# A graph-attention, linear-attention and expert kernel: the node stage's transfers regrouped, pair 1's query split moved ahead of the pair loop

## The chip, the cores and the metric

The kernel runs on one core of one Trainium2 chip. The metric is device time in microseconds (us), lower is better. A core has five instruction streams: TensorE (PE, with its weight loads as PEld), VectorE (DVE), ScalarE (ACT), GpSimd (POOL) and SyncE (SP, which here only issues transfers). Sixteen DMA engines serve the core.

## The reference

6250 nodes of 256 channels. A layer norm, then two branches added to `x`, then a top-1 mixture of eight experts, also added:

```python
xn = _layernorm(x, axis=-1)
# graph branch: one head-softmax weight per node, taken from two nodes' numbers
xt = jnp.matmul(x, weight).reshape(-1, heads, out_ch)
alpha_l = jnp.einsum('ehd,hd->eh', xt[row], attn_l)
alpha_r = jnp.einsum('ehd,hd->eh', xt[col], attn_r)
alpha = softmax(leaky_relu(alpha_l + alpha_r, 0.01), axis=1)
tmp = jnp.einsum('nh,nhd->nd', alpha[:n], xt[col[:n]])
# attention branch (8 heads of 32): sums over all nodes first, then each query
kv_mod = jnp.einsum('bhni,bhnj,bhne->bhije', kn, kn, vN)
y = A * jnp.einsum('bhni,bhnj,bhije->bhne', qn, qn, kv_mod) + ...
out = (y / y_norm) @ Wproj.T + bproj
# experts: rows go to slots of their expert, 977 at most each
buf = jnp.zeros((E, C, D)).at[idx, pos_safe].set(x, mode='drop')
hmid = relu(buf @ w1 + b1); ybuf = hmid @ w2 + b2
```

## The kernel before

The work has three stages.

**Node stage** (`build_a`, lines 216 to 654). 50 tiles of 125 nodes. For a tile `t` PE transposes the normalized rows, projects them (keys with four attention numbers a node into `p_k`, queries and values into `p_qv`, the graph rows into `p_t`) and adds the tile's contribution to the sums `p_acc` and `p_sum`. ACT takes the projections out of PSUM: line 416 the keys, line 418 the four attention numbers into `alr[:, t, :]`, line 446 the graph rows into `t_st[:, t % 2, :]`, a buffer of two. DVE and POOL form the products `feat` and `kv`. SP issues the transfers, all on one hardware queue and in one order (`sync_a`): at step `t` a piece of the zero fill of the expert slots (line 345: 82 partitions of 2088 bytes, 48 pieces), the load of tile `t + 6` (line 349: 125 partitions of 1 KB), and, when ACT has written it, the store of tile `t - 1` of the graph table (line 356: 125 partitions of 1040 bytes). Line 446 waits until the store of tile `t - 2` has landed, since it overwrites that buffer. At step 45 SP also brings what the next stage needs (`bring`: the selection matrices, 768 KB in one transfer, then four smaller ones). After the last tile line 359 stores all attention numbers in one transfer, 6250 rows of 16 bytes. The semaphore `s_zero` counts the fills and that store.

**Pair stage** (`build_b`). 25 pairs of tiles. Before its loop ACT, PE and DVE turn the sums into coefficients; ACT's line 921 and POOL's first gather wait for `s_zero`, since both the gathers and the later scatters need table and slots complete. A pair `j` needs its scaled queries `q_st` (`scaled`, DVE, line 1191), their high part (`high`, ACT, line 859) and their low part (`low`, DVE, line 1200), which PE transposes (`turn_hl`, line 1035); `gram_rows` (line 1005) is a pair's first large product on PE behind that, and the squares (`square`, line 838, ACT) feed the contraction (line 975).

**Experts** (`build_experts`): eight experts, two halves each, bound by PE. The change does not touch it.

The order of the work is written by hand: each engine's instructions in program order, joined by semaphores.

Of the kernel before, what the change touches and what calls it, by code (L numbers as in the profile page):

```python
# [26 lines left out]
PT, TILES = 125, 50  # L27
# [23 lines left out]
FILLS_A = 48  # L51
# [57 lines left out]
def inside(t, count):  # L109

    return not isinstance(t, int) or 0 <= t < count
# [104 lines left out]
def build_a(nc, sem, scope, x_v, src, dst, wg, attn_l, attn_r, wqkvT, bqkv, temp, consts, table_v, alr_v,  # L216
            slots, x_all, q_full, idx_all, cst, ident, rq, ones64, temp_p, sel, marks):

    with scope:
        q_all = q_full[0:PT]  # L220

        def sb(name, shape, dt=F32):
            return scope.enter_context(nc.sbuf_tensor(name, shape, dt))
# [17 lines left out]
        BI_A = 2  # L241
        BLANK = E * SLOTS // FILLS_A
        blank = sb("blank", [BLANK // BI_A, BI_A, RW])

# [36 lines left out]
        s_x = [sem("s_x0"), sem("s_x1")]  # L281
# [14 lines left out]
        BRING = 45  # L296
# [26 lines left out]
        def sync_a(sp, bring):  # L323

            for t in (0, 1):
                sp.dma_start(x_all[:, t, :], x_v[:, t, :]).then_inc(s_x[t], 16)
            wqkv = wqkvT.rearrange("(k p) n -> p k n", p=128)
            sp.dma_start(w_raw[:, :, W_XT:W_XT + D], wg.rearrange("(k p) n -> p k n", p=128)).then_inc(s_w, 16)
            sp.dma_start(w_raw[:, :, W_K:W_K + D], wqkv[:, :, D:2 * D]).then_inc(s_wk, 16)
            sp.wait_ge(s_x[0], 16)  # L330
            sp.dma_start(x_all[:, 2, :], x_v[:, 2, :]).then_inc(s_x[0], 16)
            sp.dma_start(w_raw[:, :, 0:D], wqkv[:, :, 0:D]).then_inc(s_wqv, 16)
            sp.dma_start(w_raw[:, :, D:2 * D], wqkv[:, :, 2 * D:3 * D]).then_inc(s_wqv, 16)
            for t in (3, 4, 5):
                sp.wait_ge(s_x[t % 2], 16 * (t // 2))
                sp.dma_start(x_all[:, t, :], x_v[:, t, :]).then_inc(s_x[t % 2], 16)
            for g in range(G):
                for r in range(R):
                    sp.dma_start(temp_p[HD * r:HD * r + HD, 0, g:g + 1],
                                 temp[R * g + r:R * g + r + 1].partition_broadcast(HD)).then_inc(s_temp, 16)  # L340
            sp.wait_ge(s_init, 2)

            def step(t, u, div):
                if inside(t, FILLS_A):
                    sp.dma_start(slots[bass.ds(t * BLANK, BLANK), :].rearrange("(p i) d -> p i d", i=BI_A),
                                 blank[:]).then_inc(s_zero, 16)
                if inside(t + 6, TILES):
                    sp.wait_ge(s_x[u], (div(0, 2) + 3) * 16)
                    sp.dma_start(x_all[:, t + 6, :], x_v[:, t + 6, :]).then_inc(s_x[u], 16)
                if isinstance(t, int) and t == BRING:  # L350
                    sp.wait_ge(s_prep, 10)
                    sp.wait_ge(s_whi, 5)
                    bring(sp)
                if inside(t - 1, TILES):
                    sp.wait_ge(s_xt, t)
                    sp.dma_start(table_v[:, t - 1, :], t_st[:, 1 - u, :]).then_inc(s_tst[1 - u], 16)
            run(sp, 0, TILES + 1, step)
            sp.wait_ge(s_alr, TILES)
            sp.dma_start(alr_v, alr[:]).then_inc(s_zero, 16)
            sp.wait_ge(s_zero, 16 * (FILLS_A + 1))  # L360
            sp.wait_ge(s_tst[0], 16 * TILES // 2)
            sp.wait_ge(s_tst[1], 16 * TILES // 2)
# [40 lines left out]
        def scalar_a(act):  # L403
# [7 lines left out]
            def step(t, u, div):  # L411
# [38 lines left out]
                if isinstance(t, int) and t == BRING + 2:  # L450
                    act.wait_ge(b_src, 16)
                    act.activation(sel[:].rearrange("p s m -> p (s m)"), sel_raw, ACT.Copy).then_inc(b_sel, 1)
# [116 lines left out]
        def vector_a(dve):  # L569

            def step(t, u, div):
# [40 lines left out]
                if inside(t + 4, TILES):  # L612
                    dve.wait_ge(s_x[u], 16 * (div(0, 2) + 3))
# [43 lines left out]
def build_b(nc, sem, scope, table, alr_table, out_v, slots, x_all, q_full, idx_all, cst, ident, coef, coef5, lin, gram,  # L657
# [3 lines left out]
    with scope:  # L661
# [90 lines left out]
        def bring(sp):  # L752

            sp.dma_start(sel_raw, pair_sel).then_inc(b_src, 16)
            sp.dma_start(wproj[:], wprojT.rearrange("(g p) n -> p g n", p=128)).then_inc(b_ld, 16)
            sp.dma_start(bproj_t[:], bproj.partition_broadcast(PT)).then_inc(b_ld, 16)
            sp.dma_start(gate_t[:], gate_w.rearrange("(k p) n -> p k n", p=128)).then_inc(b_ld, 16)
            sp.dma_start(gateb_t[:], gate_b.partition_broadcast(PT)).then_inc(b_ld, 16)
# [14 lines left out]
        def gpsimd_b(pool):  # L773
# [4 lines left out]
            pool.wait_ge(s_zero, 16 * (FILLS_A + 1))  # L778
# [48 lines left out]
        def scalar_b(act):  # L827
# [34 lines left out]
            def step(j, r, div):  # L862
# [8 lines left out]
                if isinstance(j, int) and j == 0:  # L871
                    high(1, 1)
# [47 lines left out]
            act.wait_ge(s_zero, 16 * (FILLS_A + 1))  # L920
            act.activation(s_two[:], p_dp[:, 0:D], ACT.Copy).then_inc(s_two_d, 1)
            run(act, 0, PAIR_N + 3, step)
# [257 lines left out]
        def vector_b(dve):  # L1180
# [31 lines left out]
            def step(j, r, div):  # L1212
# [36 lines left out]
                if isinstance(j, int) and j == 0:  # L1249
                    low(1, 1)  # L1250
# [127 lines left out]
            for g in range(G):  # L1378
                per_head(gram, g, 1 + HD, temp_p[:, 2, g:g + 1])
            dve.wait_ge(s_two_d, 1)  # L1380
# [3 lines left out]
                              ALU.mult).then_inc(s_fin, 1)  # L1384
            for g in range(G):
# [7 lines left out]
            scaled(1, 1)  # L1393
# [321 lines left out]
```

## Time and profile before

| what | value |
|---|---|
| median of 3 runs | 1176.8 us (1176.41 to 1178.69) |
| the profiled execution | 1176.93 us, of which the span of the profile is 1174.9 us |
| PE busy | 92% of the span |
| DVE, ACT, POOL busy | 72%, 62%, 53% |
| node stage, first to last `t_st` evacuation (line 446) | 25.1 to 312.3 us |
| pair stage, first to last `gram_rows` (line 1005) | 332.4 to 723.7 us |

A time in a row is counted from the start of the span. A share of the DMA engines is a mean over all sixteen, so that 0.125 is two engines at work and 0.31 five; where an engine works on more than one packet at once the share counts each.

### The profile page before, as it was taken

How to read it: one execution, taken by the hardware profiler on the slowest of the kernel's cores; microseconds unless marked ns; L12 is line 12 of the kernel's file. 1: busy time of each engine (PE TensorE's matmuls, PEld its weight loads, DVE VectorE, ACT ScalarE, POOL GpSimd, SP SyncE). 2: the span in 40 equal slices, each digit the busy share in tenths (PEclk: the TensorE clock that was granted, in tenths of full speed). 3: DMA queues.
4: the chain of work that ended last, by engine and by line, in shares of the span. 5: the costliest groups of instructions: out<-in, count | busy, mean ns of one | idle time of the engine just before them, and what ended most of it. 6: DMA issues, size and time to landing. Idle time of an engine off the chain costs nothing. (4 is left out here: it accounts for less than half of the span.)

```text
span 1174.9 us, 29557 instructions
## 1 busy us (share of the span) xinstructions
PE 1084.2 (92%) x9881; PEld 837.2 (71%) x9881; DVE 849.6 (72%) x2235; ACT 727.7 (62%) x1513; POOL 617.8 (53%) x612
## 2 busy tenths in 40 slices
PE   5999999999859999999999999349999999999992
PEld 4677666666636777666676666339989998899992
DVE  5999999999636777777777777435676767777753
ACT  4665666666447767777667766136676666667662
POOL 4888888788555666666666664300124223222323
PEclk8999999999979999999999999669999999999997
DMA  4222222223211122211112114131233223332200
GB/s 118 74 73 72 72 73 72 72 72 98 40 20 28 45 49 55 52 43 51 50 49 53 42 40 149 42 98 48 70 95 90 80 72 93 95 79 72 73 15 16
DMA packets 72195, 76.43 MB, mean 65 GB/s; under 512 B 30030, under 2 KB 59343, under 8 KB 72006
## 3 DMA queue, kind: packets, MB, share of 16 engines
q1 hardware_dynamic: 44800, 55.90, 16.2%
q0 software_dynamic: 26896, 19.11, 7.0%
q8 instruction: 38, 0.62, 0.2%
q10 hardware_dynamic: 432, 0.57, 0.2%
q14 instruction: 29, 0.23, 0.1%
HBM read 42.29 MB, written 35.80 MB: 66 GB/s over the span
## 5 line engine op out<-in xcount | busy, mean ns | idle before, releaser
L1506 POOL DMA_INDIRECT out<-res,token x64 | 98.3, 1536 | 307.1 <-DVE res L1679 292.5
L838 ACT ACTIVATE sq<-p_sel 128x1000 f32<-128x1000 f32 x200 | 201.9, 1011 | 71.0 <-PE p_sel L959 70.6
L391 POOL TENSOR_TENSOR feat<-qk_ext 125x544 f32<-125x544 f32 x150 | 179.0, 1223 | 27.5 <-ACT qk_ext L420 27.2
L1624 DVE TENSOR_TENSOR h_lo<-h,h_hi 128x492 fp32r<-128x492 f32 x128 | 84.8, 666 | 98.2 <-ACT h_hi L1532 97.7
L1603 PE MATMUL p_o<-w_hi,h_hi 128*123 128x256 f32 x512 | 146.2, 286 | 1.2 <-DVE h_lo L1624 1.2
L1603 PE MATMUL p_o<-w_hi,h_lo 128*123 128x256 f32 x512 | 143.8, 281 | 0.0
L1603 PE MATMUL p_o<-w_lo,h_hi 128*123 128x256 f32 x512 | 143.7, 281 | 0.0
L1528 ACT ACTIVATE h<-p_h,b_now 128x492 f32<-128x492 f32 x128 | 85.1, 665 | 75.1 <-PE p_h L1580 67.3
L576 DVE TENSOR_TENSOR feat<-p_k,qk_ext 125x2176 f32<-125x2176 f32 x50 | 121.2, 2424 | 10.3 <-ACT qk_ext L420 6.1
L975 PE MATMUL p_y<-sq,coef 128*32 128x250 f32 x1600 | 106.4, 384 | 2.4 <-ACT sq L838 2.1
L552 PE MATMUL p_acc<-feat,v 125*32 125x512 f32 x800 | 105.1, 599 | 2.0 <-POOL kv L398 2.0
L1580 PE MATMUL p_h<-xTe_hi,w_hi 128*128 128x492 f32 x256 | 99.8, 390 | 1.8 <-DVE xTe_lo L1638 1.7
L959 PE MATMUL p_sel<-q_hlT,sel 64*128 64x250 f32 x800 | 99.9, 328 | 0.0
L1580 PE MATMUL p_h<-xTe_lo,w_hi 128*128 128x492 f32 x256 | 99.3, 388 | 0.0
L1603 PEld LDWEIGHTS p_o<-w_hi,h_hi 128*123 128x123 f32 x512 | 94.1, 184 | 7.2 <-issue 2.7
L1580 PE MATMUL p_h<-xTe_hi,w_lo 128*128 128x492 f32 x256 | 99.0, 387 | 0.0
L1603 PEld LDWEIGHTS p_o<-w_lo,h_hi 128*123 128x123 f32 x512 | 94.2, 184 | 3.6
L959 PEld LDWEIGHTS p_sel<-q_hlT,sel 64*128 64x128 f32 x800 | 59.9, 186 | 51.1 <-issue 46.1
L1603 PEld LDWEIGHTS p_o<-w_hi,h_lo 128*123 128x123 f32 x512 | 94.1, 184 | 0.0
L800 POOL DMA_INDIRECT slots<-row,slot x50 | 61.9, 1237 | 51.5 <-issue 51.5
L817 POOL DMA_INDIRECT rows<-table,idx x50 | 64.7, 1295 | 32.2 <-POOL idx L813 22.4
L1532 ACT ACTIVATE h_hi<-h 128x492 fp32r<-128x492 f32 x128 | 78.8, 616 | 4.1
(228 smaller groups left out, 2777.4 us busy)
## 6 DMA issues: line engine op xcount, KB each, us to landing
q_all<-in_w SPq DMA_DIRECT2D x16, 1024.0 KB, 9.7
slots<-blank SPq DMA_DIRECT2D x48, 167.2 KB
slot_rows<-slots SPq DMA_DIRECT2D x16, 501.6 KB
table<-t_st SPq DMA_DIRECT2D x50, 127.0 KB
x_all<-in_x SPq DMA_DIRECT2D x50, 125.0 KB
out<-row SPq DMA_DIRECT2D x25, 250.0 KB
out<-res,token POOLq DMA_INDIRECT x64, 5.2
q_all<-in_b SPq DMA_DIRECT2D x1, 984.0 KB
```

The lines of the kernel that those rows point to most:

```text
L391: pool.tensor_tensor(products(u, h, h + 1), held_k(u, h, h + 1), shifted_k(u, h, h + 1), ALU.mult).then_inc(s_kkp, 1)
L552: pe.matmul(p_acc[g][q, :], v2[:, n, R * g + r, :], feat[:, n, R * g + r, 0:NF], start=first, stop=last, skip_group_check=True)
L576: dve.tensor_tensor(products(u, 0, R), raw_k(u, 0, R), shifted_k(u, 0, R), ALU.mult).then_inc(s_kk, 1)
L838: act.activation(sq[:, g, r:r + 2, 2 * h:2 * h + 2, :].rearrange("p r c n -> p r (c n)"), bank[:].rearrange("p (r n) -> p r n", r=2)[:, :, ...
L959: mm = pe.matmul(bank[:, 512 * hp + c * NP:512 * hp + (c + 1) * NP], sel[rows_, hp * CH + 2 * h + c, :], q_hlT[rows_, p, b, :], start=True ...
L975: mm = pe.matmul(p_y[g][q, 0:NP], coef[:, g, c, q], sq[:, g, r, c, :], start=g == 0 and c == 0, stop=g == 1 and c == CH - 1, skip_group_ch ...
L1506: pool.indirect_dma_start(out, bass.IndirectOffsetOnAxis(ap=token[:, (2 * p + b - 2) % 4, i:i + 1], axis=0), res[:, b, i, :], None, bounds ...
L1528: act.activation(h32[:, c % 4, :], p_h[c % 2][:, 0:HALF], ACT.Relu, bias=b1_now[:, p, c:c + 1]).then_inc(s_h32, 1)
L1532: act.activation(h_hi[:, c % 4, :], h32[:, c % 4, :], ACT.Copy).then_inc(s_hhi, 1)
L1580: mm = pe.matmul(p_h[c % 2][:, 0:HALF], w[:, p, kk, c * 128:(c + 1) * 128], x[:, b, kk, :], start=n == 0, stop=n == 5)
L1603: mm = pe.matmul(p_o[by][i // 2][0:SP_, (i % 2) * D:(i % 2 + 1) * D], a[:, cy % 4, i * SP_:(i + 1) * SP_], w[:, py, cy, :], start=cy == 0 ...
L1624: dve.tensor_tensor(h_lo[:, c % 4, :], h32[:, c % 4, :], h_hi[:, c % 4, :].bitcast(F32), ALU.subtract).then_inc(s_hlo, 1)
```

## The change

Four edits, all ahead of or at the entry of the pair loop.

- Loads of `x_all` from tile 6 on go two tiles in one transfer, at even steps, counted by a new semaphore `s_xp`.
- The zero fill goes in 24 transfers of twice the size, at odd steps, behind the table store; its source is the same `blank` tile (82 partitions), each row read twice.
- The attention numbers go out two tiles at a time, at even steps behind the table store (25 transfers of 250 rows of 16 bytes) in place of the one transfer behind the last tile.
- `bring` is cut into four parts at steps 44 to 47: three pieces of the selection matrices of 256 KB, then the four smaller loads. ACT's conversion of the selections is one step later.
- `scaled(1, 1)`, `high(1, 1)` and `low(1, 1)` of pair 1 stand ahead of the pair loop instead of within its first round.

```diff
-FILLS_A = 48
+FILLS_A = 24
-        BI_A = 2
+        BI_A, AGAIN = 2, 2
-        blank = sb("blank", [BLANK // BI_A, BI_A, RW])
+        blank = sb("blank", [BLANK // (AGAIN * BI_A), BI_A, RW])
...
-                if inside(t, FILLS_A):
-                    sp.dma_start(slots[bass.ds(t * BLANK, BLANK), :].rearrange("(p i) d -> p i d", i=BI_A),
-                                 blank[:]).then_inc(s_zero, 16)
-                if inside(t + 6, TILES):
-                    sp.wait_ge(s_x[u], (div(0, 2) + 3) * 16)
-                    sp.dma_start(x_all[:, t + 6, :], x_v[:, t + 6, :]).then_inc(s_x[u], 16)
-                if isinstance(t, int) and t == BRING:
+                if u == 0 and inside(t + 6, TILES):
+                    wait(sp, s_xp, div(0, 2) * 16)
+                    sp.dma_start(x_all[:, bass.ds(t + 6, 2), :], x_v[:, bass.ds(t + 6, 2), :]).then_inc(s_xp, 16)
+                if isinstance(t, int) and BRING <= t < BRING + 4:
                     sp.wait_ge(s_prep, 10)
                     sp.wait_ge(s_whi, 5)
-                    bring(sp)
+                    bring(sp, t - BRING)
                 if inside(t - 1, TILES):
                     sp.wait_ge(s_xt, t)
                     sp.dma_start(table_v[:, t - 1, :], t_st[:, 1 - u, :]).then_inc(s_tst[1 - u], 16)
+                if u == 0 and inside(t - 2, TILES):
+                    sp.wait_ge(s_alr, t)
+                    sp.dma_start(alr_v[:, bass.ds(t - 2, 2), :], alr[:, bass.ds(t - 2, 2), :]).then_inc(s_zero, 16)
+                if u == 1 and inside(t - 1, 2 * FILLS_A):
+                    sp.dma_start(slots[bass.ds(t * (BLANK // 2) - BLANK // 2, BLANK), :]
+                                 .rearrange("(p r i) d -> p r i d", r=AGAIN, i=BI_A),
+                                 blank[:].unsqueeze(1).to_broadcast([BLANK // (AGAIN * BI_A), AGAIN, BI_A, RW])
+                                 ).then_inc(s_zero, 16)
             run(sp, 0, TILES + 1, step)
-            sp.wait_ge(s_alr, TILES)
-            sp.dma_start(alr_v, alr[:]).then_inc(s_zero, 16)
-            sp.wait_ge(s_zero, 16 * (FILLS_A + 1))
+            sp.wait_ge(s_zero, 16 * (FILLS_A + TILES // 2))
...
-                if isinstance(t, int) and t == BRING + 2:
-                    act.wait_ge(b_src, 16)
+                if isinstance(t, int) and t == BRING + 4:
+                    act.wait_ge(b_src, 48)
...
-                if isinstance(j, int) and j == 0:
-                    high(1, 1)
...
-            act.wait_ge(s_zero, 16 * (FILLS_A + 1))
+            act.wait_ge(s_zero, 16 * (FILLS_A + TILES // 2))
             act.activation(s_two[:], p_dp[:, 0:D], ACT.Copy).then_inc(s_two_d, 1)
+            high(1, 1)
             run(act, 0, PAIR_N + 3, step)
...
-                if isinstance(j, int) and j == 0:
-                    low(1, 1)
...
+            scaled(1, 1)
             dve.wait_ge(s_two_d, 1)
...
+            low(1, 1)
...
-            scaled(1, 1)
             run(dve, 0, PAIR_N + 4, step)
```

The order of SP's instructions in the node loop, two tiles a round, before. ISA and REGISTER_ALU rows are waits and address arithmetic.

```order
L345 DMA slots<-blank 82x522
L348 ISA
L349 ISA [waits s_x0]
L349 DMA x_all<-in_x 125x256
L356 ISA [waits s_xt]
L356 DMA table<-t_st 125x260
L345 ISA
L345 DMA slots<-blank 82x522
L349 ISA [waits s_x1]
L349 DMA x_all<-in_x 125x256
L356 ISA [waits s_xt]
L356 DMA table<-t_st 125x260
```

The same round after the change, from the load on, which waits for the pair before it (line numbers are those of the changed file).

```order
L346 DMA x_all<-in_x 125x2x256
L352 REGISTER_ALU
L353 ISA [waits s_xt]
L353 DMA table<-t_st 125x260
L356 ISA [waits s_alr]
L356 DMA alr_table<-alr 125x2x4
L352 REGISTER_ALU
L353 ISA [waits s_xt]
L353 DMA table<-t_st 125x260
L358 ISA
L358 DMA slots<-blank 164x1x522
```

Six transfers a round have become five, the fill is one of 164 pieces where it was two of 82, and a store of 250 attention rows now stands between the two table stores.

DVE's order at the entry of the pair loop before, from the matrix `gram` on; `s_two` and `coef` here come out of the PSUM bank `p_dp`, and `qg` is the first instruction of pair 0.

```order
L1374 SCALAR_TENSOR_TENSOR gram<-sums,temp_p,cst 128x128
L1381 TENSOR_TENSOR s_two<-p_dp,s_two 64x256 [waits s_wh]
L1383 TENSOR_SCALAR coef<-p_dp 128x256
L1389 TENSOR_TENSOR coef<-coef,p_y 32x128 [waits s_acc,s_fin,s_ct] x2
L1374 SCALAR_TENSOR_TENSOR lin<-sums,cst 128x128 x2
L1191 TENSOR_TENSOR q_st<-q_all,rq 125x512
L1239 TENSOR_TENSOR qg<-p_dp,q_st 125x512 [waits s_gram]
L1242 TENSOR_REDUCE den<-qg 125x16 [waits s_rden0]
L1244 TENSOR_SCALAR den<-den 125x16 [waits s_rden1]
L1246 RECIPROCAL rec<-den 125x16 [waits s_den0]
L1248 COPY qg<-rec 125x512 [waits s_den0]
L1200 TENSOR_TENSOR q_hl<-q_st,q_hl 125x16x32 [waits s_qhi]
```

The same place after.

```order
L1380 SCALAR_TENSOR_TENSOR gram<-sums,temp_p,cst 128x128
L1199 TENSOR_TENSOR q_st<-q_all,rq 125x512
L1388 TENSOR_TENSOR s_two<-p_dp,s_two 64x256 [waits s_wh]
L1390 TENSOR_SCALAR coef<-p_dp 128x256
L1208 TENSOR_TENSOR q_hl<-q_st,q_hl 125x16x32 [waits s_qhi]
L1397 TENSOR_TENSOR coef<-coef,p_y 32x128 [waits s_acc,s_fin,s_ct] x2
L1380 SCALAR_TENSOR_TENSOR lin<-sums,cst 128x128 x2
L1247 TENSOR_TENSOR qg<-p_dp,q_st 125x512 [waits s_gram]
```

The scaling of pair 1's queries and their low part now stand around `s_two`, ahead of the last coefficients. On ACT the high part has likewise moved from behind pair 0's fourth square to ahead of its first.

## Rows read from the trace of the kernel before

**Rows 1.** The page: busy us of each engine, share of the span.
```profile
PE 1084.2 (92%) x9881; PEld 837.2 (71%) x9881; DVE 849.6 (72%) x2235; ACT 727.7 (62%) x1513; POOL 617.8 (53%) x612
```

**Rows 2.** Timeline, ACT, line 446: start, us, tile; [idle before <- releaser].
```profile
75.94 0.39 ACT L446 ACTIVATE t_st<-p_t 125x260 f32<-125x260 f32 x1
98.92 0.39 ACT L446 ACTIVATE t_st<-p_t 125x260 f32<-125x260 f32 x1
116.15 0.38 ACT L446 ACTIVATE t_st<-p_t 125x260 f32<-125x260 f32 x1
...
276.95 0.39 ACT L446 ACTIVATE t_st<-p_t 125x260 f32<-125x260 f32 x1 [0.98 <-DMA table<-t_st]
...
296.32 0.39 ACT L446 ACTIVATE t_st<-p_t 125x260 f32<-125x260 f32 x1 [2.74 <-DMA table<-t_st]
...
312.27 0.39 ACT L446 ACTIVATE t_st<-p_t 125x260 f32<-125x260 f32 x1
```

**Rows 3.** DMA by microsecond, node stage: stretch, its length, PEclk, DMA share, GB/s.
```profile
199.00:200.00 1.00, 1.00 0.13 48
...
202.00:203.00 1.00, 1.00 0.30 103
...
205.00:206.00 1.00, 1.00 0.13 46
```

**Rows 4.** Transfers by line: how many, KB each.
```profile
slots<-blank SPq DMA_DIRECT2D x48, 167.2 KB
...
table<-t_st SPq DMA_DIRECT2D x50, 127.0 KB
x_all<-in_x SPq DMA_DIRECT2D x50, 125.0 KB
...
alr_table<-alr SPq DMA_DIRECT2D x1, 97.7 KB
```

**Rows 5.** Timeline, SP's issues: start, us that the issue took.
```profile
25.55 0.27 SPq L356 DMA_DIRECT2D table<-t_st  x1
...
224.76 1.76 SPq L356 DMA_DIRECT2D table<-t_st  x1
```

**Rows 6.** DMA by microsecond while the attention numbers are stored (columns as Rows 3).
```profile
315.00:316.00 1.00, 1.00 0.45 33
...
320.00:321.00 1.00, 1.00 0.58 7
...
328.00:329.00 1.00, 1.00 0.38 4
```

**Rows 7.** Timeline, PE: a wait in the node stage, then entry of the pair loop.
```profile
296.85 0.41 PE L510 MATMUL p_t<-cst,xn 125*128 125x125 f32 x2 [1.83 <-ACT t_st L446]
...
321.50 0.38 PE L1115 MATMUL p_dp<-cst,qk_ext 128*128 128x128 f32 x2
...
324.12 0.65 PE L1035 MATMUL p_tr<-cst,q_hl 125*128 125x125 f32 x4
332.39 0.55 PE L1005 MATMUL p_dp<-s_two,ones 128*125 128x256 f32 x1 [7.62 <-DVE coef L1383]
```

**Rows 8.** Timeline, PE, pairs 0 and 1.
```profile
340.24 1.07 PE L1035 MATMUL p_tr<-cst,q_hl 125*128 125x125 f32 x4 [3.01 <-issue]
...
354.47 0.36 PE L1005 MATMUL p_dp<-s_two,ones 128*125 128x256 f32 x1
...
369.37 0.36 PE L1005 MATMUL p_dp<-s_two,ones 128*125 128x256 f32 x1
```

**Rows 9.** Timeline, ACT, entry of the pair loop and pair 0.
```profile
330.94 0.38 ACT L921 ACTIVATE s_two<-p_dp 128x256 fp32r<-128x256 f32 x1 [9.43 <-DMA alr_table<-alr]
...
338.17 0.62 ACT L859 ACTIVATE q_hl<-q_st 125x512 fp32r<-125x512 f32 x1
...
347.62 1.28 ACT L891 ACT_TABLE_LOAD   x1
```

**Rows 10.** Engines in pair 0: stretch, busy us (instructions) of each, PEclk, DMA, GB/s.
```profile
329.00:345.00 16.00, 9.60 (x62) 6.70 (x64) 7.43 (x18) 6.15 (x9) 10.26 (x10) 0.61 0.12 26
```

More of the change, by code:

```diff
@@ L280, in build_a @@
         s_prep, s_whi = sem("s_prep"), sem("s_whi")
-        s_x = [sem("s_x0"), sem("s_x1")]
+        s_x, s_xp = [sem("s_x0"), sem("s_x1")], sem("s_xp")
         s_stat, s_mv, s_std, s_rstd, s_xn = sem("s_stat"), sem("s_mv"), sem("s_std"), sem("s_rstd"), sem("s_xn")
@@ L295, in build_a @@
         b_ini, b_src, b_sel = sem("b_ini"), sem("b_src"), sem("b_sel")
-        BRING = 45
+        BRING = 44
         XT0 = 2 * PT
@@ L612, in step @@
                 if inside(t + 4, TILES):
-                    dve.wait_ge(s_x[u], 16 * (div(0, 2) + 3))
+                    if isinstance(t, int) and t < 2:
+                        dve.wait_ge(s_x[u], 16 * (div(0, 2) + 3))
+                    else:
+                        dve.wait_ge(s_xp, 16 * (div(4, 2) - 2))
                     dve.bn_stats(stats[:, u, :], x_all[:, t + 4, :]).then_inc(s_stat, 1)
@@ L750, in gate_and_positions, with bring @@
             return 0 if inside(j - 2, PAIR_N) else 2, 4 if inside(j - 3, PAIR_N) else 2
[L752 to L758, printed above, removed]
+        def bring(sp, n):
+            if n < 3:
+                part = slice(n * 512, (n + 1) * 512)
+                sp.dma_start(sel_raw[:, part], pair_sel[:, part]).then_inc(b_src, 16)
+            else:
+                sp.dma_start(wproj[:], wprojT.rearrange("(g p) n -> p g n", p=128)).then_inc(b_ld, 16)
+                sp.dma_start(bproj_t[:], bproj.partition_broadcast(PT)).then_inc(b_ld, 16)
+                sp.dma_start(gate_t[:], gate_w.rearrange("(k p) n -> p k n", p=128)).then_inc(b_ld, 16)
+                sp.dma_start(gateb_t[:], gate_b.partition_broadcast(PT)).then_inc(b_ld, 16)
         def sync_b(sp):
@@ L777, in gpsimd_b @@
             pool.wait_ge(s_tst[1], 16 * TILES // 2)
-            pool.wait_ge(s_zero, 16 * (FILLS_A + 1))
+            pool.wait_ge(s_zero, 16 * (FILLS_A + TILES // 2))
             def step(j, r, div):
```

## The prediction, on record before the changed kernel was run

> **What bounds the kernel now.** I read the page first: PE is busy 92% of the span [rows 1], so nearly every microsecond gained or lost is one in which PE starts earlier or later. The change touches two places, the node stage and the entry of the pair loop, and I take them in turn.
>
> *Node stage.* The timeline of ACT's line 446, which writes the graph rows of each tile, gives the pace. Tiles 9 to 13 come every (98.92 - 75.94) / 4 = 5.745 us, tiles 16 to 43 every (276.95 - 116.15) / 27 = 5.956 us, and in the second stretch the line waits, 0.98 us in the row shown, for its buffer's store to land [rows 2]. So from about tile 17 on the stores set the pace, 0.21 us a tile slower than the engines could go. Why are stores late? The microsecond windows show it. The DMA share never falls below about 0.13, which is two engines of sixteen, with 46 to 48 GB/s, and in between it is 0.30, near five engines, with 103 GB/s [rows 3]. A fill piece (82 partitions) thus runs on two engines at 23 to 24 GB/s each, loads and stores of 125 partitions on five. The two engines of the fill also do their fifth of the rest: 167.2 / 2 + 125.0 / 5 + 127.0 / 5 = 134.0 KB [rows 4], or 137.2 thousand bytes, a tile, in 5.956 us: 23.0 GB/s. That is all they do when alone with a fill, so these two engines have no idle time, and they are the bound of the node stage. SP feels it as well: the issue of a store took 0.27 us with an empty queue, 1.76 us later on [rows 5]. One more stall stands at 296.32: line 446 waits 2.74 us [rows 2], PE 1.83 us [rows 7], behind the 768 KB of selections and the rest of `bring`.
>
> *Entry of the pair loop.* ACT's line 921 waits 9.43 us for the store of the attention numbers, which ends the wait at 330.94 [rows 9]. DVE's `s_two` and `coef` hang on it, and PE's `gram_rows`, the first row at 332.39, waits 7.62 us [rows 7]. Then pair 0 takes 354.47 - 332.39 = 22.08 us from `gram_rows` to `gram_rows`, pair 1 takes 369.37 - 354.47 = 14.90 us [rows 7, 8]. In pair 0, PE has 3.01 us idle ahead of line 1035, the transposes of pair 1's queries [rows 8], whose high part ACT begins only at 338.17, behind four squares [rows 9]; and after the idle time the granted clock is 0.61 on average over 16 us, that is, mostly the lower level of 1.2 GHz [rows 10].
>
> **The change, part by part.**
>
> *Loads and fills in pairs.* The bytes stay: 2 x 137.2 thousand on each of the two engines in two tiles, 11.91 us. Six transfers become four. Is there a fixed part on the engines in each? Two tiles' bytes at the 23.5 GB/s of a fill alone (the middle of 46 and 48, halved [rows 3]) take 274.4 / 23.5 = 11.68 us, so at most 0.23 us of 11.91 is left for six transfers, 0.04 us each. Two fewer in two tiles gain 0 to 0.08 us, over 25 pairs 0 to 2 us; I take 0. The double fill stands as a lump of 7.3 us in front of one store in two. It does not change the pace where the engines never rest, and it makes line 446's wait uneven. A load is issued some three tiles (17 us) ahead of its use, which covers the uneven pace; without that cover each late load would hold up DVE's statistics.
>
> *Attention numbers in pairs.* This is the dear part. The single store moves 6250 pieces of 16 bytes. Its steady rate is 7 GB/s; it runs from where the last table store's bytes end, within 315 to 316, to 328.6 (a share of 0.38 against 0.58 in the last window is 0.65 us) [rows 6]: 13.5 us, or 13.5 / 25 = 0.54 us for a pair's 250 pieces. Before, this time lay behind the node stage. Now the two engines that bound the stage must fit it in: 11.91 + 0.54 = 12.45 us for two tiles against PE's 11.49. All 25 of them cost 13.5 us. Bounds: 0 if pieces this small slip in between the large ones, and 1.08 us a pair if the one store had twice the engines at work that a pair's has. Its share of 0.58 is 9.3 engines, and I can't tell from the windows whether that is ten engines or five with two packets each in flight [rows 6]. I take 0.54. The Trainium skill bears on that choice (DMA: Bandwidth & Descriptors, the section on why a DMA increments its semaphore by 16): a hardware-queue transfer uses the largest count up to 16 that divides both sides' slowest dimension. By it, 125 partitions mean five engines in either form and 0.54 us stays; it also leaves the new fill, 82 on one side and 164 on the other, on two engines, as I assume.
>
> *Selections in three pieces.* 256 KB each instead of 768 KB with four more loads behind it, and no x load beside them any more: PE's 1.83 us stall at 296.85 goes [rows 7]. Bounds 0 to -2.7. The conversion on ACT (line 452) stands one step later, in a step in which ACT waits for the last keys; nothing queues behind it but that tile.
>
> *End of the node stage.* 13.5 - 1.8 = 11.7 us later than before. The last fill is issued at step 47 and is done before the last store, and the last two tiles' attention numbers follow the last table store by 0.54 us instead of 13.5.
>
> *Entry.* Before, the last table store's bytes ended near 315.1, 2.8 us after the last line 446, and a wait ended 330.94 - 328.65 = 2.3 us after the bytes it waited for [rows 2, 6, 9]. So `s_zero` is now complete 2.8 + 0.5 + 2.3 = 5.6 us after that line. The sources of `s_two` were ready on PE at 321.9, 9.6 us after it [rows 2, 7]. The wait of 9.43 us is gone, and POOL's first gathers, which wait for the same semaphore, move up by 13 us. What is late next is PE's own work: it is busy until 324.8 with the products in front of `gram_rows` (line 1035, 324.12 + 0.65) [rows 7]. From the end of `s_two` on ACT to `gram_rows` there were 332.39 - 331.32 = 1.07 us [rows 7, 9]; from 322.3 that makes 323.4, still before 324.8. Gain: 332.39 - 324.8 = 7.6 us. Pair 1's `high` (0.62 us [rows 9]) and `scaled` and `low` (as long or a little longer) now stand in front of pair 0's squares and of the last coefficients. They are covered by PE's work up to 324.8 and `gram_rows` itself; without that cover they would cost 0.6 us.
>
> *Pair 0.* Its 3.01 us gap has its cause removed, and without the idle 7.6 us the clock has no reason shown here to fall: it was still at its full 2.4 GHz at 321, after the gap of 1.83 us and all the node stage's others [rows 6, 7]. I price pair 0 as pair 1, 14.90 us. It lacks the projections that pair 1 has, and has ACT's table load of 1.28 us instead [rows 9]. Gain: 22.08 - 14.90 = 7.2 us; bounds 3.0 (the gap alone) and 8.5.
>
> *Sum*, against the profiled execution's 1176.93 us, which is the span and 2.0 us around it and lies 0.1 above the median: 1176.9 + 13.5 - 1.8 - 7.6 - 7.2 = **1173.8 us**.
>
> **The rivals.** A measurement of this kernel can tell about 0.2%, 2.4 us, from no change.
>
> *The node stage gets cheap (0.18).* The small pieces overlap with the large ones, two in flight on an engine, as the share of 0.58 allows [rows 6], or regrouping frees the engines more than the bytes say. At 0.1 us a pair: 1173.8 - 11 = 1162.8. At the floor, where PE sets 5.745 from tile 17 on, it is 27 x 0.21 = 5.7 us more: 1155 or so. Against it: the bytes of a tile fill the two engines' time by themselves [rows 3, 4].
>
> *Small pieces are dearer: slower (0.18).* Now two neighbours' rows are written at once behind large pieces, where the one store had the engines to itself. The 25 stores pay off only below (1.8 + 7.6 + 7.2) / 25 = 0.66 us each; from there on the kernel is slower, and at the upper bound of 1.08 it takes 1176.9 + 27.0 - 16.6 = 1187.3 us. For it: the double share [rows 6]. A page of the Trainium skill speaks for this side (DMA: Bandwidth & Descriptors, rules for kernel authors): coalesce small transfers, since under 64 KB one pays mostly overhead; here one of 97.7 KB becomes 25 of 3.9 KB. The row's 0.04 us of fixed part a transfer says that such overhead lies beside the engines' work, not in it. Were it the some 2 us that the page fits for the software path, held by the engines, 25 stores would be 50 us, an estimate from the page that the six transfers in 11.91 us speak against.
>
> *Pair 0 stays as long (0.08).* The wait moves to POOL's gathers or ACT, and only the 7.6 us come back: 1176.9 + 11.7 - 7.6 = 1181.0. Against it: the gathers start 13 us earlier, pair 0 only 7.6.
>
> *The forecast (0.56).* Its own range is 1170 to 1178: 0.40 to 0.70 us a store of attention numbers, and pair 0 at 3 to 8.5.
>
> **How the numbers follow.** Faster by over 0.2% (below 1174.4) takes the cheap case, 0.18, and 0.39 of the forecast's 0.56: 0.57. Same takes 0.16. Slower takes the dear case, pair 0's, and 0.01 of the forecast's: 0.27. The range of eight in ten is 1164 to 1183: it leaves out most of the cheap case and the upper half of the dear one.
>
> **What the profile after would show.** Line 446's pace: 12.4 to 12.5 us for two tiles, in turns short and long, the long wait on odd or even tiles alone, and a share of DMA that again never falls below 0.13. A last line 446 near 324, not 312. No 1.83 us gap near tile 46. Line 921's counterpart without a wait on a DMA; `gram_rows` 12.5 us behind the last line 446 instead of 20.1; pair 0 at 14 to 16 us, at full clock. The forecast is wrong if the two-tile pace is 11.5 to 12.0 (cheap) or over 12.7 (dear), or if PE waits again between the last tile and pair 1.

## The result: slower, by 1.1%

The changed kernel takes 1190.4 us (median of 4 runs, 1188.6 to 1192.1) against 1177.3 (1176.4 to 1178.7) for the kernel before: ratio 1.0107, 95% interval 1.0087 to 1.0127. The forecast was 1173.8 us, range 1164 to 1183: a gain was forecast and a loss came. The profiled execution took 1188.6 us, with a span of 1186.6. Line numbers are now those of the changed file: ACT's evacuation of the graph rows is L449 (it was 446), `gram_rows` L1013, `s_two` L928.

The page: busy us of each engine.

```profile
PE 1082.9 (91%) x9881; PEld 835.6 (70%) x9881; DVE 858.6 (72%) x2235; ACT 728.0 (61%) x1513; POOL 619.8 (52%) x612
```

PE's busy time is 1.3 us less than in [rows 1], so the 11.7 us that the span grew by are idle time of PE. The timeline of L449 says where:

```profile
119.02 0.39 ACT L449 ACTIVATE t_st<-p_t 125x260 f32<-125x260 f32 x1 [2.45 <-DMA table<-t_st]
124.04 0.39 ACT L449 ACTIVATE t_st<-p_t 125x260 f32<-125x260 f32 x1
...
303.10 0.39 ACT L449 ACTIVATE t_st<-p_t 125x260 f32<-125x260 f32 x1 [2.41 <-DMA table<-t_st]
...
338.11 0.39 ACT L449 ACTIVATE t_st<-p_t 125x260 f32<-125x260 f32 x1 [1.70 <-DMA table<-t_st]
```

119.02 is tile 15, 303.10 tile 43, 338.11 tile 49. Tile 15 in the kernel before:

```profile
110.41 0.38 ACT L446 ACTIVATE t_st<-p_t 125x260 f32<-125x260 f32 x1
```

The pace is (303.10 - 119.02) / 14 = **13.15 us for two tiles**, against 11.91 before [rows 2] (11.90 from tile 15 on). It goes in turns, 5.0 us and 8.1 us, and only the long turn waits for a store. Tile 15 already comes 8.6 us later than before, tile 43 26.15 us later than in [rows 2], tile 49 25.8.

PE and ACT at the entry of the pair loop:

```profile
303.63 0.40 PE L513 MATMUL p_t<-cst,xn 125*128 125x125 f32 x2 [1.60 <-ACT t_st L449]
...
340.19 1.07 PE L555 MATMUL p_acc<-feat,v 125*32 125x512 f32 x8 [2.17 <-POOL kv L401]
...
348.71 0.37 PE L1013 MATMUL p_dp<-s_two,ones 128*125 128x256 f32 x1
...
363.65 0.36 PE L1013 MATMUL p_dp<-s_two,ones 128*125 128x256 f32 x1
```

```profile
346.10 0.38 ACT L928 ACTIVATE s_two<-p_dp 128x256 fp32r<-128x256 f32 x1 [0.41 <-PE p_dp L1123]
```

The wait of 9.43 us for the attention numbers [rows 9] has become 0.41 us for PE, `gram_rows` has no idle time ahead of it where it had 7.62 [rows 7], and pair 0 takes 363.65 - 348.71 = 14.94 us instead of 22.08. The window that answers to [rows 10] has the clock at its full 2.4 GHz:

```profile
345.00:361.00 16.00, 14.39 (x143) 10.31 (x142) 9.15 (x26) 12.82 (x19) 12.90 (x13) 1.00 0.16 35
```

So the entry did what was asked of it and the node stage lost more. PE begins the last tile's `p_acc` at 340.19 where it began at 316.01: +24.2 us. From there to `gram_rows` 8.52 us pass instead of 16.38: -7.9. Pair 0: -7.1. That is +9.2; +1.3 come in pairs 2 to 24 and +1.2 in the rest (at the end).

In the node stage something stands in the trace that [rows 3] do not have. DMA in slices of 0.2 us, with the columns of [rows 10] (the last three are the granted clock, the DMA share and GB/s):

```profile
198.80:199.00 0.20, 0.20 (x2) 0.20 (x3) 0.20 (x1) 0.20 (x1) 0.20 (x1) 1.00 0.66 42
199.00:199.20 0.20, 0.20 (x4) 0.20 (x3) 0.03 (x2) 0.15 (x1) 0.20 (x1) 1.00 0.00 0
199.20:199.40 0.20, 0.20 (x4) 0.20 (x4) 0.20 (x1) 0.00 (x0) 0.09 (x1) 1.00 0.00 0
199.40:199.60 0.20, 0.20 (x4) 0.20 (x3) 0.20 (x2) 0.00 (x0) 0.00 (x0) 1.00 0.03 10
199.60:199.80 0.20, 0.20 (x3) 0.20 (x2) 0.20 (x2) 0.00 (x0) 0.00 (x0) 1.00 0.00 0
199.80:200.00 0.20, 0.20 (x2) 0.15 (x2) 0.14 (x1) 0.02 (x1) 0.00 (x0) 1.00 0.11 42
```

The view counts a packet's time and bytes whole in the slice in which the packet starts. So for 0.8 us next to no packet starts, although a fill and a load are under way, and the engines are not free: packets that start just ahead of the gap take 0.9 to 1.4 us instead of some 0.05 to 0.1. Of the 700 such slices from 130 to 270 us, 43 have less than 20 GB/s; in the kernel before, none of 700, and the lowest is 41 GB/s. This count, "dead slices", goes with the pace in the main: with the fill on two engines it is 0 to 4 up to 12.6 us and 14 to 43 above, but not in proportion (17 at 13.01, 40 at 12.98 in the table below).

The packets themselves show a little more. Those of 16 bytes take 9 ns each, 50 of them on each of five engines or 0.45 us a pair of tiles. The slow ones are others: of the 44 packets over 0.4 us from 130 to 270 us, 22 are of the load and 22 of the fill, and none is of the table store, though that stands right behind the small pieces. In the kernel before there are 21, all of the load, and the longest takes 0.9 us where it is 1.8 here.

### The profile page after: what moved, and what is told of

It reads as the page before. It is cut to its first block and busy times, and to the rows that moved or that the text cites. A ratio compares the mean times of both kernels' runs of the same rounds, so it can differ in the third digit from the quotient of the medians.

```text
span 1186.6 us, 29560 instructions
## 1 busy us (share of the span) xinstructions
PE 1082.9 (91%) x9881; PEld 835.6 (70%) x9881; DVE 858.6 (72%) x2235; ACT 728.0 (61%) x1513; POOL 619.8 (52%) x612
## 3 DMA queue, kind: packets, MB, share of 16 engines
q1 hardware_dynamic: 45050, 55.90, 16.2%
## 5 line engine op out<-in xcount | busy, mean ns | idle before, releaser
L579 DVE TENSOR_TENSOR feat<-p_k,qk_ext 125x2176 f32<-125x2176 f32 x50 | 121.2, 2424 | 12.9 <-ACT qk_ext L423 12.6
```

What stands on the lines that cost most here:

```text
L579: dve.tensor_tensor(products(u, 0, R), raw_k(u, 0, R), shifted_k(u, 0, R), ALU.mult).then_inc(s_kk, 1)
```

## The experiments

Which of the five edits costs the time? Theory S was that the stores of 16-byte pieces themselves cost the 1.2 us of a pair of tiles, F that the doubled fill does, X that the loads in pairs do. All paces below are for two tiles, (tile 43 - tile 15) / 14 in the timeline of the `t_st` evacuation; ratios are to the kernel before on the same chip. A pace is read from one execution. The runs of the kernels with small stores spread more than the others' (e12 1167.2 to 1174.3, with the profile at 1169.4; e8 1197.0 to 1209.0, with the profile at 1207.2), and 2.5 us of time are 0.1 us of pace, so differences of 0.1 or 0.2 us between them say little. Dead slices are counted from 130 to 270 us, 700 in each kernel.

| kernel | time | ratio [95%] | pace | dead slices |
|---|---|---|---|---|
| before | 1177.3 | | 11.90 | 0 |
| changed | 1190.4 | 1.0107 [1.0087, 1.0127] | 13.15 | 43 |
| e1 numbers in pairs alone | 1192.1 | 1.0127 [1.0110, 1.0144] | 12.65 | 14 |
| e2 changed, numbers in one store | 1173.6 | 0.9960 [0.9946, 0.9974] | 11.97 | 0 |
| e3 entry edits alone | 1171.4 | 0.9947 [0.9930, 0.9963] | 11.89 | 0 |
| e4 changed, single fills | 1194.8 | 1.0141 [1.0124, 1.0158] | 13.01 | 17 |
| e5 before, fill on sixteen engines | 1170.8 | 0.9939 [0.9921, 0.9957] | 11.57 | idle time of its own |
| e6 changed, fill on sixteen | 1160.9 | 0.9855 [0.9821, 0.9888] | 11.57 | as e5 |
| e7 as e1, pieces of 32 bytes | 1177.6 | 1.0003 [0.9985, 1.0020] | 12.20 | 0 |
| e8 as e1, one store a tile | 1203.6 | 1.0205 [1.0147, 1.0264] | 13.31 | 24 |
| e9 changed, single loads | 1174.2 | 0.9967 [0.9952, 0.9983] | 12.58 | 4 |
| e10 as e6, single loads | 1158.6 | 0.9844 [0.9816, 0.9873] | 11.57 | as e5 |
| e11 changed, numbers behind the fill | 1173.5 | 0.9958 [0.9941, 0.9976] | 12.40 | 3 |
| e12 changed, load between | 1172.0 | 0.9943 [0.9920, 0.9966] | 12.21 | 0 |
| e13 changed, two single loads ahead | 1187.3 | 1.0072 [1.0055, 1.0089] | 12.98 | 40 |

**e1: the attention numbers in pairs, nothing else.**

```diff
+                if u == 0 and inside(t - 2, TILES):
+                    sp.wait_ge(s_alr, t)
+                    sp.dma_start(alr_v[:, bass.ds(t - 2, 2), :], alr[:, bass.ds(t - 2, 2), :]).then_inc(s_zero, 16)
             run(sp, 0, TILES + 1, step)
-            sp.wait_ge(s_alr, TILES)
-            sp.dma_start(alr_v, alr[:]).then_inc(s_zero, 16)
```

> The kernel before with one edit: the attention numbers go out two tiles at a time in the node loop, none behind it. Theory S (the 16-byte pieces themselves cost the two saturated engines 1.2 us a pair of tiles): pace of two tiles 13.1 us, last t_st evacuation 25 x 1.2 = 30 us minus the slack of the first tiles later, near 336; the 7.6 us of entry and most of the idle time come back; 1177 + 25 - 8 to - 15 = 1187 to 1194. Theory F (the doubled fill with its rows read twice costs 0.7 of the 1.2 us, the pieces the 0.54 us of the prediction): pace 12.45 us, last evacuation near 324, 1174 to 1182. Theory X (it is the loads in pairs): as F.

Its pace, tiles 15 and 43 (12.65 us), and its pair 0:

```profile
115.79 0.39 ACT L447 ACTIVATE t_st<-p_t 125x260 f32<-125x260 f32 x1 [1.46 <-DMA table<-t_st]
...
292.83 0.39 ACT L447 ACTIVATE t_st<-p_t 125x260 f32<-125x260 f32 x1 [1.22 <-DMA table<-t_st]
```

```profile
346.21 0.36 PE L1006 MATMUL p_dp<-s_two,ones 128*125 128x256 f32 x1
...
351.78 0.62 PE L1036 MATMUL p_tr<-cst,q_hl 125*128 125x125 f32 x4 [2.39 <-ACT q_hl L860]
...
365.06 0.56 PE L1006 MATMUL p_dp<-s_two,ones 128*125 128x256 f32 x1
```

Neither S nor F as stated: the small stores cost 12.65 - 11.90 = 0.75 us a pair, not 0.54 and not 1.2, and there is a second part, 13.15 - 12.65 = 0.5 us, that needs another of the edits. The total is as high as S said because the entry edits are missing here: pair 0 still has its gap and takes 18.85 us.

**e2: the changed kernel with the numbers in one store behind the stage** (the reverse of the diff above).

> The changed kernel with the attention numbers in one store behind the node stage, everything else as changed. Theory S: pace 11.9 us for two tiles, as before; last t_st evacuation near 311; the wait for the store stands at the entry again; about the time before less the selection stall and the 3 us gap of pair 0, 1172 to 1176. Theory F: pace 12.6 us, last evacuation near 327, then the wait of 13 us for the store as well: 1186 to 1192.

Tiles 15, 43 and 49:

```profile
112.10 0.39 ACT L448 ACTIVATE t_st<-p_t 125x260 f32<-125x260 f32 x1 [1.08 <-DMA table<-t_st]
...
279.62 0.39 ACT L448 ACTIVATE t_st<-p_t 125x260 f32<-125x260 f32 x1 [1.22 <-DMA table<-t_st]
...
312.93 0.39 ACT L448 ACTIVATE t_st<-p_t 125x260 f32<-125x260 f32 x1
```

As S had it. Without the small stores the regrouped loads and fills are nearly free, 0.07 us a pair. The selections' price shows here too: tile 43 to tile 49 takes 312.93 - 279.62 = 33.3 us against 35.3 in [rows 2], 2.0 us less.

**e3: `scaled`, `high` and `low` of pair 1 ahead of the loop, nothing else.**

> The kernel before with pair 1's scaled, high and low ahead of the pair loop, nothing else. The wait for the store of the attention numbers stays (PE idle 7.6 us ahead of gram_rows). If pair 0's extra length is the 3.0 us gap alone, pair 0 takes 19 us and the kernel 1174; if the edit removes the drop of the granted clock too, 14.9 us and 1170; if the drop comes from the 7.6 us of idle time, as the prediction has it, pair 0 stays near 19 us.

```profile
332.09 0.55 PE L1004 MATMUL p_dp<-s_two,ones 128*125 128x256 f32 x1 [6.10 <-DVE coef L1381]
...
349.55 0.36 PE L1004 MATMUL p_dp<-s_two,ones 128*125 128x256 f32 x1
```

Pair 0 takes 17.46 us instead of 22.08, between the expected 19 and 14.9, behind an idle time that is still 6.1 us. The edit is worth 4.6 us without the rest: the gap of 3.0 us and a part of the time at the lower clock. The last 2.5 us (to 14.94) came in the changed kernel, where the idle time is gone too; e6 below shows that this is not the whole condition.

**e4: the changed kernel with 48 single fills, one a step, ahead of the load.**

> The changed kernel with the zero fill in 48 single pieces, one a step, ahead of the load, as before; loads, selections, numbers and entry as changed. Theory S: pace stays at 13.1 us for two tiles, 1188 to 1191. Theory F: pace 12.45 us, last t_st evacuation near 322, 1174 to 1178. Theory X (loads in pairs cost the time): pace 13.1 us here as well, but not in the kernel before with the numbers in pairs.

13.01 us: F falls, the form of the fill is no cause of the pace. (The time is 4.4 us above the changed kernel's because of the entry: `gram_rows` comes 16.7 us behind the last evacuation instead of 10.6, with the granted clock at 0.52 from 342 to 346, and pair 0 takes 17.1 us.) e1 and e4 differ in the node loop only in the loads, single there, in pairs here. Yet e2 has loads in pairs and 11.97. So neither alone makes the second part; both together do.

**e5 and e6: the fill from 96 partitions**, in the kernel before and in the changed kernel.

```diff
-FILLS_A = 48
+FILLS_A = 41
...
-                if inside(t, FILLS_A):
-                    sp.dma_start(slots[bass.ds(t * BLANK, BLANK), :].rearrange("(p i) d -> p i d", i=BI_A),
+                if inside(t - 3, FILLS_A):
+                    sp.dma_start(slots[bass.ds(t * BLANK - 3 * BLANK, BLANK), :].rearrange("(p i) d -> p i d", i=BI_A),
                                  blank[:]).then_inc(s_zero, 16)
```

> The kernel before with the zero fill in 41 pieces of 192 rows from 96 partitions (steps 3 to 43) instead of 48 of 164 rows from 82: the same bytes, on more engines. If the two engines of the fill are the bound of the node stage, its share of the DMA no longer stays at 0.13, the pace from tile 17 on falls from 5.956 to 5.745 us and the last t_st evacuation comes 5.7 us earlier: 1171. If the memory or SP's queue is the bound, nothing changes: 1177.

> The changed kernel with the fill in 41 pieces of 192 rows from 96 partitions, one a step: loads, numbers, selections and entry as changed. If the small pieces only cost what they take from the two engines that have no idle time, the cost of the numbers vanishes: pace 11.5 us for two tiles, last t_st evacuation near 306, gram_rows 10.5 us behind it, 1154 to 1158. If a store of small pieces also holds back whatever follows it (the next table store, which ACT waits for), the pace stays above 12 us and the kernel takes 1163 or more.

Tiles 15, 43 and 49 of e5:

```profile
110.36 0.39 ACT L446 ACTIVATE t_st<-p_t 125x260 f32<-125x260 f32 x1
...
272.36 0.38 ACT L446 ACTIVATE t_st<-p_t 125x260 f32<-125x260 f32 x1
...
305.82 0.39 ACT L446 ACTIVATE t_st<-p_t 125x260 f32<-125x260 f32 x1
```

Its DMA by microsecond, at the place of [rows 3]:

```profile
199.00:200.00 1.00, 1.00 (x7) 0.82 (x6) 0.93 (x5) 0.55 (x3) 0.20 (x1) 1.00 0.75 241
...
203.00:204.00 1.00, 1.00 (x27) 0.66 (x20) 1.00 (x1) 0.11 (x1) 1.00 (x2) 1.00 0.00 0
```

In the microsecond of the fill the engines now move 241 GB/s, and later in the round they have microseconds with no packet at all. ACT no longer waits for a store, and the last evacuation of e5 is 6.4 us earlier (305.82 against 312.27). The pace is 11.57 us, near the 11.49 forecast for PE alone. That the two engines of the fill bound the stage is shown. By the rule in the Trainium skill (DMA: Bandwidth & Descriptors, the section on why a DMA increments its semaphore by 16), the largest count up to 16 that divides both sides' slowest dimension, 96 partitions go on 16 engines and 82 on two; the trace agrees, with 241 against 46 to 48 GB/s.

With all edits on top (e6) the pace is the same 11.57 us: the small stores are hidden, as its first theory had it, and the last evacuation is at 306.43. It still missed its 1154 to 1158, at the entry: `gram_rows` comes 14.5 us behind the last evacuation, not 10.5, and pair 0 took 17.43 us. In e10, which has the same program at this place, they are 12.3 and 14.94. `gram_rows` of pairs 0 and 1, e6, then e10:

```profile
320.96 0.35 PE L1011 MATMUL p_dp<-s_two,ones 128*125 128x256 f32 x1 [0.50 <-DVE coef L1388]
...
338.39 0.41 PE L1011 MATMUL p_dp<-s_two,ones 128*125 128x256 f32 x1
```

```profile
317.71 0.36 PE L1008 MATMUL p_dp<-s_two,ones 128*125 128x256 f32 x1
...
332.65 0.37 PE L1008 MATMUL p_dp<-s_two,ones 128*125 128x256 f32 x1
```

Windows of e6 from 312 on:

```profile
312.00:316.00 4.00, 4.00 (x40) 2.16 (x39) 1.25 (x10) 2.12 (x4) 3.21 (x3) 0.68 0.16 37
...
332.00:336.00 4.00, 3.33 (x35) 1.61 (x28) 2.01 (x4) 2.75 (x4) 2.60 (x4) 0.50 0.03 5
```

The granted clock is 0.68 and 0.50 here; e10 has 1.00 in all windows to 336. Over pair 0 PE is idle for about the same time (2.2 us in e6, 2.4 in e10) and busy for 15.2 us against 12.5, so the 2.5 us are slower work, not waits. Ahead of the first fall PE was busy for 2.0 of the 4 us from 308 to 312 in e6, for 2.8 in e10. The 0.50 us ahead of `gram_rows` come from one of the moved instructions: DVE's scaling of pair 1's queries took 2.56 us in e6 (0.68 in e10), ahead of `s_two` and `coef`. Why, no run shows.

**e7 and e8: the size and the number of the stores.** e7 is e1 with `alr_table[bass.ds(t * PT - 2 * PT, 2 * PT), :].rearrange("(p i) d -> p i d", i=2)` as the destination, e8 is e1 with a store of `alr[:, t - 1, :]` at each step. e7 leaves out the right place of the numbers: they land at other nodes' rows, so its output is not the reference's, and it is for the time alone.

> Numbers in pairs alone (as the first experiment) but written as 125 pieces of 32 bytes a pair, each partition's two rows side by side: the numbers land at other rows, so the graph branch's weights are those of other nodes; nothing else differs. If a store costs by its pieces, the 0.74 us a pair of tiles that the first experiment showed over 11.91 fall to 0.37: pace 12.28 us. If it costs by the transfer, 12.65 us stays. If by the bytes, 12.65 us as well.

> Numbers alone, one store a tile: 50 stores of 125 pieces of 16 bytes. If a store costs by its pieces, the pace stays at 12.65 us for two tiles, as with 25 stores; if by the transfer, it is 11.91 + 2 x 0.74 = 13.4 us and the last t_st evacuation comes 18 us later than with stores in pairs.

The same bytes in half as many pieces of 32 bytes cost 12.20 - 11.90 = 0.30 us, in one transfer of 16-byte pieces 0.75, in two of them 1.41 (in the slowest but one of e8's runs). The last evacuation of e8 comes 13.0 us later than e1's where 18 were expected. So "by its pieces" holds from e1 to e7 and fails from e1 to e8, and "by the transfer" the other way round. What one can say: at this place in the queue each *transfer* of 16-byte pieces brings some 0.7 us, of which a part is dead time of all engines (14 slices in e1, 24 in e8), and with 32-byte pieces there is none (0 slices). The Trainium skill (DMA: Bandwidth & Descriptors, Specifications) says that below 512 bytes a piece becomes a read-modify-write. Both sizes are below it and only one of them leaves dead slices, so being below it can't by itself make the difference, and no run here shows the mechanism.

**e9, e10: loads one tile at a time**, in the changed kernel and in e6. **e11: the numbers behind the fill.**

```diff
-                if u == 0 and inside(t - 2, TILES):
-                    sp.wait_ge(s_alr, t)
-                    sp.dma_start(alr_v[:, bass.ds(t - 2, 2), :], alr[:, bass.ds(t - 2, 2), :]).then_inc(s_zero, 16)
                 if u == 1 and inside(t - 1, 2 * FILLS_A):
...
+                if u == 1 and inside(t - 3, TILES):
+                    wait(sp, s_alr, t - 1)
+                    sp.dma_start(alr_v[:, bass.ds(t - 3, 2), :], alr[:, bass.ds(t - 3, 2), :]).then_inc(s_zero, 16)
```

> The changed kernel with the loads of x one tile at a time, as before; doubled fills, numbers in pairs, selections and entry as changed. If loads in pairs are what the changed kernel pays beyond the 0.74 us a pair of tiles that numbers in pairs cost alone, the pace is 12.6 to 12.7 us for two tiles, the last t_st evacuation 10 us earlier than in the changed kernel (near 328), and the kernel takes 1180. If the doubled fill is as good a reason, the pace stays at 13.1 us and the time at 1190.

> The kernel with the fill in 41 pieces from 96 partitions, numbers in pairs, selections in pieces and the entry edits, and the loads one tile at a time. Where no DMA engine is short of time, loads in pairs should make no difference: 1161 as with loads in pairs, pace 11.5 us. If loads in pairs cost there too (the last table stores of the stage land later), 1158 to 1160.

> The changed kernel with each store of attention numbers behind the doubled fill at the odd step and ahead of the next load, instead of between the two table stores. If a store of 16-byte pieces holds up whatever its engines do next, the pace stays at 13.1 us and the time at 1190. If it holds up only the table store behind it, for which ACT waits, the pace falls to 12.6 us or less: 1180 or less.

Tiles 15 and 43 of e11:

```profile
114.02 0.39 ACT L451 ACTIVATE t_st<-p_t 125x260 f32<-125x260 f32 x1 [1.51 <-DMA table<-t_st]
...
287.67 0.39 ACT L451 ACTIVATE t_st<-p_t 125x260 f32<-125x260 f32 x1 [1.46 <-DMA table<-t_st]
```

In e11 the last two tiles' numbers follow the loop. e9 takes away 16 us with the loads' form, e11 17 with the numbers' place (both paces as expected, e9's time 6 us better than the 1180). That leaves two explanations: the size of the load, or the order in SP's queue. In the two kernels at 13.0 us and more with stores in pairs (changed, e4) the numbers are followed by no load until the next table store; in those at 12.4 to 12.65 (e1, e9, e11) a load stands between. e10 is the fastest kernel of this study: 1158.6 us, 1.6% below the kernel before. Its time lies in the range expected if loads in pairs cost something there too, but its pace is e6's. In the profiled executions, 4.6 us apart, 1.0 us is there at the last evacuation (0.9 of it at tile 15 already), 2.3 come between that and `gram_rows` and 2.5 in pair 0, where the clock differs (above). So from tile 15 on the loads' form makes no difference where the engines have time.

**e12 and e13: size against order.** e12 keeps the load of two tiles and moves it to the odd step, between the numbers and the next table store; e13 keeps the place and makes it two loads of one tile.

```diff
-                if u == 0 and inside(t + 6, TILES):
+                if u == 1 and inside(t + 5, TILES):
                     wait(sp, s_xp, div(0, 2) * 16)
-                    sp.dma_start(x_all[:, bass.ds(t + 6, 2), :], x_v[:, bass.ds(t + 6, 2), :]).then_inc(s_xp, 16)
+                    sp.dma_start(x_all[:, bass.ds(t + 5, 2), :], x_v[:, bass.ds(t + 5, 2), :]).then_inc(s_xp, 16)
```

```diff
                 if u == 0 and inside(t + 6, TILES):
+                    for v in range(2):
+                        sp.wait_ge(s_x[v], (div(0, 2) + 3) * 16)
+                        sp.dma_start(x_all[:, t + 6 + v, :], x_v[:, t + 6 + v, :]).then_inc(s_x[v], 16)
```

> The changed kernel with the load of two tiles at the odd step, between the attention numbers and the next table store, instead of at the even step; still one transfer of two tiles. The kernels with a pace of 13.1 us so far had no load of x between the numbers and the next table store (changed kernel; single fills), those with 12.3 to 12.65 us had one (numbers alone in the kernel before; single loads; numbers behind the fill). If that order is the cause, the pace is 12.3 to 12.5 us and the kernel takes 1172 to 1175. If it is the size of the load (two tiles in one transfer), 13.1 us and 1190.

> The changed kernel with the loads as two transfers of one tile each, one behind the other at the even step, where the changed kernel has one of two tiles; so there is no load between the numbers and the next table store. If the order is the cause, the pace stays at 13.1 us and the time at 1190; if the size of the load is, 12.4 us and 1174.

Tiles 15 and 43 of e12, then of e13:

```profile
111.41 0.39 ACT L449 ACTIVATE t_st<-p_t 125x260 f32<-125x260 f32 x1 [1.09 <-DMA table<-t_st]
...
282.28 0.39 ACT L449 ACTIVATE t_st<-p_t 125x260 f32<-125x260 f32 x1 [1.49 <-DMA table<-t_st]
```

```profile
119.75 0.39 ACT L450 ACTIVATE t_st<-p_t 125x260 f32<-125x260 f32 x1 [2.24 <-DMA table<-t_st]
...
301.44 0.39 ACT L450 ACTIVATE t_st<-p_t 125x260 f32<-125x260 f32 x1 [2.17 <-DMA table<-t_st]
```

It is the order, not the size of the load. One load, moved by one step, takes the pace from 13.15 to 12.21 us and the kernel from 1.1% slower than before to 0.6% faster; two small loads at the old place leave 12.98 us and 40 dead slices. SP's issues over one round in the changed kernel, then in e12, show the order and who is queued behind whom (start, us that the issue took):

```profile
196.51 0.85 SPq L346 DMA_DIRECT2D x_all<-in_x  x1
198.44 3.90 SPq L353 DMA_DIRECT2D table<-t_st  x1
202.57 1.52 SPq L356 DMA_DIRECT2D alr_table<-alr  x1
204.34 3.29 SPq L353 DMA_DIRECT2D table<-t_st  x1
207.84 0.84 SPq L358 DMA_DIRECT2D slots<-blank  x1
```

```profile
196.91 0.80 SPq L353 DMA_DIRECT2D table<-t_st  x1
197.94 0.72 SPq L356 DMA_DIRECT2D alr_table<-alr  x1
198.98 5.08 SPq L346 DMA_DIRECT2D x_all<-in_x  x1
204.31 2.66 SPq L353 DMA_DIRECT2D table<-t_st  x1
207.18 0.87 SPq L358 DMA_DIRECT2D slots<-blank  x1
```

In e12 the numbers cost 12.21 - 11.97 (e2) = 0.24 us a pair, in the changed kernel 13.15 - 11.97 = 1.18, for the same stores.

The move also spreads the large transfers more evenly between the two table stores. That alone is not the cause: e2 has the uneven order and 11.97 us, e11 has it with the small stores and 12.40. What does sort the kernels is the entry right behind the numbers: a load in e9, e11 and e12 (0.24 to 0.61 us over e2), a fill in e1 (0.75 over the kernel before) and e4 (1.0 over e2), a table store in the changed kernel and e13 (1.18 and 1.01). e1 and e8 have a load between too, but behind the fill. The slow packets agree: the fill has 22 over 0.4 us in the changed kernel, 34 in e1, 37 in e4, 20 in e13, 8 in e9, 4 in e11 and none in e12, e2 and e7.

## Why the prediction was wrong, step by step

- **What bounds the node stage** was right, and e5 shows it: with the fill on sixteen engines the pace falls to 11.57 us and ACT waits for no store.
- **Loads and fills in pairs at 0**: 0.07 us a pair alone (e2). As a term of its own it holds. What the prediction left out is that this edit also moved the odd tile's load away from between the numbers and the next table store.
- **Attention numbers in pairs at 0.54 us, bounds 0 to 1.08: the step that failed.** It measured 1.18 us in the changed kernel, 0.75 alone, 0.24 in e12. The term was sized from the one bulk store, where small pieces follow small pieces, as engine time that simply adds to the bytes. As engine time that is about right (0.45 us by the packets). The runs show a cost that the bulk store can't show: packets of the fill and the load that follow the small pieces take up to 1.8 us, for up to 0.8 us hardly a packet starts, and how much this costs depends on the next entries of the queue. The upper bound assumed a sum of engine times too, so it was no bound. The rival "small pieces are dearer" was the case that came, and 25 x 1.18 = 29.5 us is beyond even its 27. The profile was forecast with a DMA share that never falls below 0.13; it falls to 0.03 over a whole microsecond (199 to 200).
- **The end of the stage**: forecast 11.7 us later, measured 24.2 on PE. Tile 43 alone is 26.15 us later.
- **Selections in pieces, -1.8 us**: -2.0 in e2. In the changed kernel tile 43 to 49 is only 0.3 us shorter than before, but at the slower pace.
- **Entry, -7.6 us**: -7.9 from the last tile's `p_acc` on. `s_two` waits for PE, as forecast, and no longer for a DMA. From the last evacuation to `gram_rows` it is 10.6 us where 12.5 were forecast. That the moved instructions are covered by PE's work held here, and not in e6, where DVE's scaling took 2.56 us and PE waited 0.50.
- **Pair 0, -7.2 us**: -7.1, 4.6 by the moved split alone (e3). The reason for the rest was put too firmly: without the idle 7.6 us the clock "has no reason shown here to fall". In e6 and e4 it fell without them, so that it stayed up in the changed kernel is in part luck.
- **Not in the sum**: 1.3 us in the pair stage, of which 0.8 are one pair at 17.0 instead of 16.2 us, which some kernels have and others not, with and without the change, and 1.2 us behind it. Their cause is open.

With e9's 12.58 us, or e12's 12.21, the same edits give 1174.2 and 1172.0 us, where the sum had 1173.8. That is agreement in size and not in mechanism: the sum priced the small pieces without regard to what they stand next to. The chance of 0.18 for the dear case rested on a bound taken from another situation. What stays open is why a load right behind helps and why 16 and 32 bytes differ; the packets show which of them are slow, not the cause.

## What to carry to other kernels

A small scattered store in the middle of a saturated queue is not priced by its bytes or its pieces: look at what is queued right behind it. Here a load there cost least (0.24 to 0.61 us), a fill or the table store most (0.75 to 1.18). When transfers are regrouped, write the new order of the queue down and ask of each entry what it now stands next to; here one load moved by one step was worth 1.6%. And where two of sixteen DMA engines are the bound, change the partition count of the transfer first: that gave 0.6% alone, took the small stores out of the pace, and with the other edits gave 1.5% (1.6% with single loads).

## What the runs showed of the hardware

- A store of 250 pieces of 16 bytes on five DMA engines, two of them with no idle time, lengthened a round by 0.24 to 1.18 us, depending on its neighbours in the queue, while its packets took 9 ns each; 125 pieces of 32 bytes cost 0.30 us at the place where the 16-byte form cost 0.75.
- Behind 16-byte stores hardly a packet started for up to 0.8 us with work under way (none from 199.0 to 199.4), while single packets of the load and the fill took 0.9 to 1.8 us. No slice of the kernel before, e2, e3 or e7 was like that.
- The granted clock in pair 0 fell to 0.50 in e6 and stayed at 1.00 in e10, with the same program and about the same idle time in that pair (2.2 and 2.4 us), and pair 0 took 2.5 us more. It fell in e4 as well (0.52 from 342 to 346).
- The same DVE instruction, the scaling of pair 1's queries, took 0.68 us in e10 and 2.56 us in e6.
